# Channel-mix receptance as plain fp32 products, ahead of the key blocks

## What was changed

The four parts of mixed tokens for the receptance are made first, then those for the keys. The receptance's panel (`REC`) is no longer staged and split: it is loaded once, unsplit, into its ring slot, and the product takes the mixed tokens as they are, one plain fp32 matmul for each of 16 (block, part) pairs instead of three fp32r ones. The parts are not split into hi and lo either. The receptance stands ahead of all keys on TensorE, its PSUM banks move, and the sigmoids follow it at once. The interleaved start of the first two key blocks (`cm_first_keys`) is gone: all key blocks go through `cm_keys`. The hi and lo splits of `KEY1` take the places that `REC`'s splits had, `VAL0`'s splits move ahead of the first key block's result, and from there on the stream of raw panels is one shorter. GpSimd's addition of own rows reads as before in the diff: it is not touched.

```diff
@@ -220,10 +220,9 @@
     rl, at = fixed("cm_rl", [P, 2, OWN], F32, at)
     mx_at = k0 + KT * OWN * 4
-    cm_mx = [fixed(f"cm_mx{i}", [P, OWN], F32, mx_at + i * OWN * 4)[0] for i in range(3)]
-    cm_mx += [fixed(f"cm_mx{i + 3}", [P, OWN], F32, at - 2 * OWN * 4 + i * OWN * 4)[0] for i in range(2)]
-    assert mx_at + 3 * OWN * 4 <= k0 + 2 * KT * OWN * 4
-    CMX = len(cm_mx)
+    cm_mk, mr_at = fixed("cm_mk", [P, KT, OWN], F32, mx_at)
+    cm_mr, _ = fixed("cm_mr", [P, KT, OWN], F32, mr_at)
+    assert mr_at == k0 + 2 * KT * OWN * 4
     kv0 = at
@@ -281,8 +280,9 @@
     plain = {K: fixed("wp_k", [P, KT, D], F32, ring0 + R * SLOT + PANEL * 4)[0],
              V: fixed("wp_v", [P, KT, D], F32, ring0 + O * SLOT + PANEL * 4)[0],
              R: fixed("wp_r", [P, KT, D], F32, ring0 + R * SLOT)[0],
-             O: fixed("wp_o", [P, KT, D], F32, ring0 + O * SLOT)[0]}
-    split_order = [K, V, KEY0, REC, KEY1, VAL0, KEY2, VAL1, KEY3, VAL2, VAL3, Q0, Q1, O0, O1]
+             O: fixed("wp_o", [P, KT, D], F32, ring0 + O * SLOT)[0],
+             REC: fixed("wp_rec", [P, KT, D], F32, ring0 + (REC % RING) * SLOT)[0]}
+    split_order = [K, V, KEY0, KEY1, VAL0, KEY2, VAL1, KEY3, VAL2, VAL3, Q0, Q1, O0, O1]
     place_in_order = {n: i for i, n in enumerate(split_order)}
     ff_source = [(w, n) for w in ("w_gate", "w_up") for n in range(NI)] + [("w_down", n) for n in range(NI)]
@@ -293,7 +293,7 @@
     MAGS_TM = 6
     stream = [("w", n) for n in (K, V, KEY0)] + [("m", i) for i in range(MAGS_TM)]
-    stream += [("w", n) for n in (REC, KEY1, VAL0, KEY2)]
+    stream += [("w", n) for n in (KEY1, VAL0, KEY2)]
     AFTER_KEY = [[("m", 6)], [("w", VAL1)], [("w", KEY3)], [("w", VAL2)], [("m", 7)], [("w", VAL3)], [("m", 8)],
                  [("m", 9)], [("m", 10)], [("m", 11)], [("w", Q0)], [("w", Q1), ("w", O0)]]
...
@@ -417,7 +418,7 @@
     cm_halo = bank(4)
     cm_pT = [bank(i) for i in (5, 0, 1, 7)]
     cm_pK = [bank(4), bank(3)]
-    cm_pR = [bank(i) for i in (5, 7, 0, 1)]
+    cm_pR = [bank(i) for i in (3, 4, 5, 7)]
     cm_acc = [bank(i) for i in (0, 1, 2, 7)]
     ctx_banks = [[bank(6), bank(2)], [bank(5), bank(6)]]
     pMean = bank(6)
@@ -530,6 +531,8 @@
             sp.wait_ge(*panel_used[CK - RING])
             sp.dma_start(ctx_k[:, :, :], t["w_k"].rearrange("(k p) n -> p k n", p=P)).then_inc(ck_in, 16)
+            sp.wait_ge(*panel_used[REC - RING])
+            load_plain(REC)
             for i in range(last_mag + 1, early + 1):
                 load_raw(i)
@@ -879,7 +882,7 @@
             tm_receptance(c, 2)
             tm_receptance(c, 3)
             magnitudes(next(mags))
-            weight_high(REC)
+            weight_high(KEY1)
             for gi, (a, b) in enumerate(CM_GROUPS):
@@ -888,27 +891,25 @@
                     s.activation(cm_hp[:, j, :], xt[:, j, :], ACT.Copy,
                                  scale=cm_sc[:, 0, j:j + 1]).then_inc(cm_hp_done, 1)
-            def cm_part(n):
-
-                wait(act, cm_xlo_done, n - CMX + 1)
-
-                wait(act, cm_mx_done, n - KT + 1)
-                s.activation(cm_mx[n % CMX][:, :], cm_pT[n % KT], ACT.Copy,
-                             scale=gain[:, 3 + n // KT, n % KT:n % KT + 1]).then_inc(cm_part_done, 1)
-
-            def cm_high(n):
-                act.wait_ge(cm_mx_done, n + 1)
-                dest = cmx_hi if n < KT else k_hi[1]
-                s.activation(dest[:, n % KT, :], cm_mx[n % CMX][:, :], ACT.Copy).then_inc(cm_xhi_done, 1)
-
-            for n in range(KT + 1):
-                if n < KT:
-                    act.wait_ge(cm_T_done, n + 1)
-                    cm_part(n)
-                if n >= 1:
-                    cm_high(n - 1)
-            for n in range(KT):
-                cm_part(KT + n)
+            def cm_part(i, k):
+
+                if i == 0:
+                    act.wait_ge(cm_mx_done, k + 1)
+                s.activation((cm_mk, cm_mr)[i][:, k, :], cm_pT[k], ACT.Copy,
+                             scale=gain[:, 3 + i, k:k + 1]).then_inc(cm_part_done, 1)
+
+            def cm_high(k):
+                act.wait_ge(cm_mx_done, KT + k + 1)
+                s.activation(cmx_hi[:, k, :], cm_mk[:, k, :], ACT.Copy).then_inc(cm_xhi_done, 1)
+
+            for k in range(KT):
+                act.wait_ge(cm_T_done, k + 1)
+                cm_part(1, k)
+            for k in range(KT):
+                cm_part(0, k)
+                if k:
+                    cm_high(k - 1)
+            cm_high(KT - 1)
             def kv_take(part):
@@ -929,21 +930,17 @@
                 s.activation(k_hi[m // KT % 2][:, m % KT, :], rl[:, m % 2, :], ACT.Copy).then_inc(khi_done, 1)
-            for n in range(KT, 2 * KT):
-                cm_high(n)
-            weight_high(KEY1)
             weight_high(VAL0)
+
+            for tt in range(TT):
+                act.wait_ge(rec_done, tt + 1)
+                s.activation(gate[:, tt, :], cm_pR[tt], ACT.Sigmoid).then_inc(gate_done, 1)
+            kv_take(0)
             for m in range(IT):
                 cm_k_high(m)
                 for kind, n in AFTER_KEY[m - KT] if m >= KT else ():
                     weight_high(n) if kind == "w" else magnitudes(n)
                 if m == KT - 1:
-
-                    for tt in range(TT):
-                        act.wait_ge(rec_done, tt + 1)
-                        s.activation(gate[:, tt, :], cm_pR[tt], ACT.Sigmoid).then_inc(gate_done, 1)
-                        if tt == 1:
-                            kv_take(0)
                     weight_high(KEY2)
             s.activation(nothing[:, :], zero[:, 0:1], ACT.Exp)
@@ -1284,7 +1281,7 @@
             tm_reciprocals(c, 1)
-            weight_low(REC)
+            weight_low(KEY1)
             cm_stat = Chain(dve, cm_stats)
             stat.settle()
             for a, b in CM_GROUPS:
@@ -1304,35 +1301,33 @@
                             .broadcast_to([P, 2, KT]), ALU.mult).then_inc(cm_shift_done, 1)
             dve.wait_ge(cm_shift_done, 1)
-            def cm_low(n):
-                dve.wait_ge(cm_xhi_done, n + 1)
-                hi, lo = (cmx_hi, cmx_lo) if n < KT else (k_hi[1], k_lo[1])
-                v.tensor_tensor(lo[:, n % KT, :], cm_mx[n % CMX][:, :], hi[:, n % KT, :].bitcast(F32),
+            def cm_low(k):
+                dve.wait_ge(cm_xhi_done, k + 1)
+                v.tensor_tensor(cmx_lo[:, k, :], cm_mk[:, k, :], cmx_hi[:, k, :].bitcast(F32),
                                 ALU.subtract).then_inc(cm_xlo_done, 1)
-            def cm_mix(n):
-                i, k = n // KT, n % KT
-                dve.wait_ge(cm_part_done, n + 1)
-                a = cm_mx[n % CMX]
+            def cm_mix(i, k):
+                dve.wait_ge(cm_part_done, (1 - i) * KT + k + 1)
+                a = (cm_mk, cm_mr)[i][:, k, :]
                 v.tensor_tensor(a[:, 0:1], a[:, 0:1], cm_first[:, i, k:k + 1], ALU.add)
                 v.scalar_tensor_tensor(out=a[:, 1:OWN], in0=cm_pT[k][:, 0:OWN - 1], scalar=rest[:, 3 + i, k:k + 1],
                                        in1=a[:, 1:OWN], op0=ALU.mult, op1=ALU.add).then_inc(cm_mx_done, 1)
-            cm_mix(0)
-            cm_mix(1)
-            for n in range(2, KT):
-                cm_low(n - 2)
-                cm_mix(n)
-            cm_low(KT - 2)
-            cm_low(KT - 1)
-            for n in range(KT, 2 * KT - 1):
-                cm_mix(n)
+            for k in range(KT):
+                cm_mix(1, k)
+            cm_mix(0, 0)
+            cm_mix(0, 1)
+            cm_low(0)
+            cm_mix(0, 2)
+            cm_low(1)
+            cm_mix(0, 3)
+            cm_low(2)
+            cm_low(3)
+            weight_low(VAL0)
+
             def cm_relu(m):
                 dve.wait_ge(key_done, m + 1)
-                if m < 2:
-
-                    dve.wait_ge(cm_xlo_done, KT + m)
                 if m >= 2:
                     dve.wait_ge(klo_done, m - 1)
@@ -1349,15 +1344,6 @@
             for m in range(IT):
                 cm_relu(m)
-                if m < 2:
-                    cm_low(KT + 2 * m)
-                    if m == 0:
-                        cm_mix(2 * KT - 1)
-                    cm_low(KT + 2 * m + 1)
-                if m == 1:
-                    weight_low(KEY1)
-                if m == 2:
-                    weight_low(VAL0)
                 if m == KT:
                     weight_low(KEY2)
                 for kind, n in AFTER_KEY[m - 1 - KT] if m > KT else ():
@@ -1820,26 +1806,13 @@
                 cols = slice(m % KT * P, (m % KT + 1) * P)
                 return mm(cm_pK[m % 2], wh[:, k, cols], cmx_lo[:, k, :], start=False, stop=k == KT - 1)
-            def cm_first_keys():
-
-                pe.wait_ge(lo_done, place_in_order[KEY0] + 1)
-                pe.wait_ge(cm_shift_done, 1)
-                wh, wl = w_hi[KEY0 % RING], w_lo[KEY0 % RING]
-                for k in range(KT):
-                    pe.wait_ge(cm_xhi_done, k + 1)
-                    for m in range(2):
```

(40 more changed lines are left out.)

## The program it belongs to

```python
def _L0_attn_ref(x, ...):                 # RWKV block, B=2, T=2048, C=512, I=2048
    h = rmsnorm(x, ln1_w)                 # time mix first
    ...
    x = x + r * wkv @ W_out
    h = rmsnorm(x, ln2_w)                 # channel mix: the part that is changed
    sh = shift(h)                         # the token before
    xk = h * time_mix_k2 + sh * (1 - time_mix_k2)
    xr = h * time_mix_r2 + sh * (1 - time_mix_r2)
    k2 = jnp.square(jax.nn.relu(xk @ W_key2))      # 512 -> 2048
    r2 = jax.nn.sigmoid(xr @ W_recept2)            # 512 -> 512, the receptance
    return x + r2 * (k2 @ W_value2)                # 2048 -> 512
...
    x = x + _L0_attn_ref(_layernorm(x), ...)
    x = x + _L0_xattn_ref(_layernorm(x), ctx_768, ...)   # 16 heads over 128 context rows
    x = x + _L0_ffn_ref(_layernorm(x), ...)              # ternary weights: need the mean |w|
```

## Where the time went without the edit

| What | Number |
| --- | --- |
| Median time (3 runs) | 413.38 us |
| Profiled execution | 411.6 us, its slowest core's span 409.8 us |
| TensorE (PE) busy | 375.1 us, 92% of the span |
| VectorE (DVE) busy | 318.6 us, 78% |
| ScalarE (ACT) busy | 227.2 us, 55% |
| GpSimd (POOL) busy | 110.4 us, 27% |
| Chain that ended last | PE 51%, DVE 25%, ACT 8%, issue 7%, DMA 4% |
| Granted TensorE clock over 164.6 to 262 us | 1.00 |
| One part of the mixed tokens: ScalarE L896, VectorE L1318 | 683 ns, 743 ns |

### One profiled run, no edit

One profiled execution on the slowest core, in us unless ns is written; L12 is line 12 of the kernel. 1 busy time (PEld: TensorE's weight loads), 2 busy tenths in 40 slices (PEclk: granted clock), 3 DMA queues, 4 the chain that ended last, 5 costly groups with the idle time before them and its releaser, 6 DMA issues.

```text
span 409.8 us, 5131 instructions; the slowest of 8 cores (407.4 to 409.8 us)
## 1 busy us (share of the span) xinstructions
PE 375.1 (92%) x1810; PEld 275.8 (67%) x1810; DVE 318.6 (78%) x567; ACT 227.2 (55%) x425; POOL 110.4 (27%) x121
## 2 busy tenths in 40 slices
PE   0589899999999998999999999979987899999995
PEld 0457688888888547788888878738874458744542
DVE  4899999992999996995848066977986965888662
ACT  4476999665433406748633286042669972445571
POOL 1001135030122243000040000219768661612221
PEclk9999999999999999999999999989996989999999
DMA  8965209924037311556953999406365342000001
GB/s 171 305 190 168 67 8 254 323 104 102 0 76 243 120 26 56 150 130 207 264 145 110 294 337 276 164 0 201 109 205 179 130 120 87 1 2 0 27 26 51
DMA packets 27784, 55.58 MB, mean 136 GB/s; under 512 B 1264, under 2 KB 1648, under 8 KB 27760
## 3 DMA queue, kind: packets, MB, share of 16 engines
q1 hardware_dynamic: 27760, 55.27, 45.5%
HBM read 54.22 MB, written 1.05 MB: 135 GB/s over the span
## 4 chain that ended last, share of the span: by engine, by line
PE 51%; DVE 25%; ACT 8%; issue 7%; DMA 4%; POOL 3%; SPq 0%; POOLq 0%; DVEq 0%; ACTq 0%
PE ps L1817 6%; PE ps L1945 5%; PE ps L1998 5%; PE ps L1887 5%; PE ps L1641 4%; PE ps L1646 4%; PE ps L1642 4%; DMA raw<-in_w_down 3%; PE ps L1821 3%; PE ps L1862 3%; DVE tm_ab L1203 2%; DVE w_lo L1103 2%; PE ps L2084 2%; PE ps L1987 2%; DVE tm_xi L1224 2%
## 5 line engine op out<-in xcount | busy, mean ns | idle before, releaser
L1103 DVE TENSOR_TENSOR w_lo<-raw,w_hi 128x2048 fp32r<-128x2048 f32 x15 | 34.2, 2283 | 7.7 <-ACT w_hi L742 7.7
L1641 PE MATMUL ps<-tm_x_hi,w_hi 128*128 128x512 f32 x80 | 32.0, 400 | 1.2 <-ACT tm_x_hi L786 1.2
L1642 PE MATMUL ps<-tm_x_hi,w_lo 128*128 128x512 f32 x80 | 31.6, 395 | 0.0
L821 ACT ACTIVATE raw<-raw 128x2048 f32<-128x2048 f32 x12 | 23.0, 1913 | 15.0 <-DMA raw<-in_w_down 15.0
L742 ACT ACTIVATE w_hi<-raw 128x2048 fp32r<-128x2048 f32 x14 | 26.8, 1920 | 7.8 <-PE ps L1887 3.1
L1817 PE MATMUL ps<-cm_x_hi,w_hi 128*128 128x512 f32 x64 | 25.3, 396 | 0.4 <-DVE cm_rl L1340 0.4
L1887 PE MATMUL ps<-w_hi,cm_k_hi 128*128 128x512 f32 x64 | 25.0, 390 | 0.0
L1817 PE MATMUL ps<-cm_x_hi,w_lo 128*128 128x512 f32 x64 | 24.9, 390 | 0.0
L1887 PE MATMUL ps<-w_lo,cm_k_hi 128*128 128x512 f32 x64 | 24.9, 389 | 0.0
L1887 PE MATMUL ps<-w_hi,cm_k_lo 128*128 128x512 f32 x64 | 24.9, 389 | 0.0
L777 ACT ACTIVATE tm_mx<-ps,gain 128x512 f32<-128x512 f32 (+1 forms) x36 | 20.3, 654 | 7.4 <-PE ps L1631 7.3
(11 more groups left out here) (252 smaller groups left out, 1061.2 us busy)
## 6 DMA issues: line engine op xcount, KB each, us to landing
raw<-in_w_gate SPq DMA_DIRECT2D x8, 1024.0 KB, 6.9
raw<-in_w_up SPq DMA_DIRECT2D x8, 1024.0 KB, 6.0
raw<-in_w_down SPq DMA_DIRECT2D x8, 1024.0 KB, 7.4
raw<-in_w_key SPq DMA_DIRECT2D x5, 1024.0 KB, 8.9
raw<-in_w_value SPq DMA_DIRECT2D x5, 1024.0 KB, 7.7
tm_xi<-in_x SPq DMA_DIRECT2D x2, 1024.0 KB, 13.3
raw<-in_w_q SPq DMA_DIRECT2D x2, 1024.0 KB, 7.0
raw<-in_w_o SPq DMA_DIRECT2D x2, 1024.0 KB, 6.8
```

The source lines that it names most:

```text
L821: s.activation(w, w, ACT.Abs, accum_out=sums[:, i // NI, i % NI:i % NI + 1]).then_inc(mag_done, 1)
L1103: v.tensor_tensor(w_lo[n % RING][:, :, :], raw[home[i]][:, :, :], w_hi[n % RING][:, :, :].bitcast(F32), ALU.subtract).then_inc(lo_done, 1)
L1641: mm(out[:, 0:N[c]], w_hi[i][:, k, cols], xh[k], start=k == 0, stop=False)
L1642: mm(out[:, 0:N[c]], w_lo[i][:, k, cols], xh[k], start=False, stop=False)
```

## Timing with the edit

About level: a run takes 0.4% more time than it did.

The changed kernel takes 1.004 times the time of the kernel before (95% interval 1.0024 to 1.0056), so 413.15 x 0.004 = 1.7 us more (1.0 to 2.3 us), and about 414.8 us.

What follows compares the result with a forecast made beforehand. TensorE was taken to bound the kernel where the change acts: 3.0 us more for the plain product, less 0.8 us of small waits, made the stretch 2.2 us longer, so 415.6 us, range 413.2 to 418.2 us.

Steps and rivals of the forecast that it cites:

- Small waits: First four key blocks on TensorE: 11.66 us before, 10.88 us running freely; the change was to remove 0.8 us of waiting.
- The forecast's sum: First keys and receptance on TensorE: 13.9 + 10.9 = 24.8 us against 22.54 us before, 2.2 us longer.
- The price of a plain product: Receptance on TensorE: 0.87 us per plain product, 13.9 us for 16, 3.0 us more than the three fp32r passes.
- the four splits that each of VectorE and ScalarE loses: Splits of the receptance's mixed parts: TensorE did not wait for them, so removing them was off the path.
- the receptance panel's 2.15 us split on the chain: VectorE at 148.50 us: this split is on the chain and is replaced by an equal split of KEY1.
- The feared way to a clearly slower kernel: Unsplit panel's load delays KEY1's hi split and channel mix's start by 6 us or more: 422 us; slower by over 2%, chance 0.06.
- everything after shifts as a whole: Channel mix behind the first keys and receptance: it waits for key and value blocks and moves as a whole.

Runs made afterwards that it cites:

- the last two runs: Side by side on one chip: the unedited changed kernel, ratio 1.0052 to the kernel before, and it with three fp32r matmuls for each plain product, 0.9975.
- the first three edits: Changed kernel with three fp32r matmuls per plain product, 407.5 us; with the plain product in its old place, 411.2 us; with KEY1's split moved behind the mixed tokens, 410.3 us.

## Looking back

### Why the prediction was right

The receptance's plain fp32 products are the main cause of the longer time. They take 13.74 us of TensorE, which bounds channel mix, where the three split passes took 10.88 us: 2.86 us more. With three fp32r matmuls of the same shape put back in place of each plain one, and all else as changed, the kernel took 0.9975 times the time of the kernel before, while the changed kernel on the same chip took 1.0052 times; the matmuls alone make the difference. Small waits of about 0.8 us that the new order removes take part of it back.

- The forecast was 415.6 us, 2.2 us more than before, within 413.2 to 418.2 us. Measured is a ratio of 1.004, about 414.8 us, 1.7 us more (1.0 to 2.3). The forecast's sum holds at full clock only; at a granted clock of 0.81 the same step was 4.2 us instead of 2.86 us, and the forecast did not name the clock as a condition.
- The price of a plain product was read from time mix's plain products, 0.433 us between records and two records each, 13.9 us for 16. Measured 13.74 us in the new place. The Trainium skill, "FP8 and Floating Point Precision", "TensorE Precision Notes", gives true fp32 four passes through the array. Here one plain product took 13.74 / 16 = 0.859 us and one fp32r matmul 0.227 us, a factor of 3.8, and 1.05 and 0.2625 us at a granted clock of 0.81, a factor of 4.0, so the trace agrees or is near to it. Fewer instructions, 16 products for 48, were not less work: a plain one is dearer than the three that it replaces.
- That the first key blocks would lose their small waits of 0.8 us was right, and the trace shows it: four key blocks took 11.66 us before and 10.9 us after. The cause is the order. With the plain product left in the old place behind the keys, its start came only 0.13 us earlier, because VectorE still mixed the receptance's parts before it emptied the first key block's bank. By the chains the new order is thus a gain of about 0.7 us inside a change that loses 2.9 us. The kernels with three fp32r matmuls in the new order, 0.9 us and 0.25% faster than the kernel before, bear that out. The spans of the plain product in the old and in the new place, 411.2 us each, do not show it, but they come from different measurements. The sum, 2.86 - 0.8 = 2.1 us, is the 2.09 us by which the stretch from the first of these products to the fifth key block grew.
- That TensorE waited for none of the four splits that each of VectorE and ScalarE loses was nearly right. VectorE had 7.1 us less work in the stretch, and TensorE, which set its length, was busy for all but 0.2 us of it in both kernels. But two of VectorE's four, 0.60 and 0.68 us, stood on the chain before the change, ahead of the fourth key block; they are part of the small waits that the forecast took off under another head. With the splits gone and the order kept, the gain was the 0.13 us.
- That the receptance panel's 2.15 us split on the chain would be replaced by an equal one of KEY1 was right, at 148.72 us, 2.15 us. What such a place is worth was not sized in the forecast. With that split moved behind the mixing, the receptance's product began 0.8 us earlier, counted from the end of VectorE's last reciprocals, and spans were about 0.9 us shorter (give or take 0.7 us); VectorE then waited 1.10 us for TensorE's last output products, so most of the rest could not be had.
- The feared way to a clearly slower kernel, KEY1 late behind the unsplit panel, did not come about: KEY1's hi split began at 139.75 us, 0.21 us later than the split in its place before, and ended 7 us before VectorE came to that panel at 148.72 us.
- That everything after shifts as a whole held on the core that the forecast was read from: from the fifth key block to the end of channel mix it was 65.6 us against 65.8 us. On three of six cores at full clock TensorE had another wait of 0.5 to 1.2 us in that part, against 0 to 0.9 us before; that is not small against the 1.7 us measured, and the sum had no term for it.

### What to carry to other kernels

Where TensorE bounds a stretch, price a product by its start-to-start time in the form that it will have, from the same form elsewhere in the trace: here a plain fp32 matmul cost 0.86 us and three split ones 0.68 us, whatever the plain form saved on other engines. Price it at the clock that the kernel will be granted too: at 0.81 it was 1.05 us against 0.79 us. Judge the parts of a bundled change apart, as a better order can hide in a slower kernel. And when work leaves the chain, see that nothing of equal length is put in its place: 0.8 us of that 2.15 us was to be had.

### What the runs showed of the hardware that was not expected

- How much dearer the plain form is depends on the granted clock. At 1.00, 48 fp32r matmuls of 512 columns took 10.88 us and the 16 plain products that replace them 13.74 us, 26% more. At 0.81 they took 12.60 us and 16.80 us, 33% more. So the plain form slowed down by a factor of 1.22, about what the clock gives (1 / 0.81 = 1.23), and the fp32r form by 1.16 only. Why the fp32r form does not follow the clock in full was not tried.
- The clock granted to one and the same kernel differs between measurements. The kernel before had a mean granted clock of 0.98 to 1.00 on all cores in the first profile and a median of 413.2 us; on the chip of the last two runs it was near 0.955 and the median 424.2 us; on the chip of the first three edits some cores had 0.99 and others 0.92 in the same run, and the median was 426.7 us. Already 424.2 against 413.2 us is 2.7%, more than six times the effect studied, so only comparisons on one chip, or of cores at one clock, could carry it.
- The granted clock can fall within a stage in which TensorE's load does not change. In the last two runs, core 2, it was 1.00 from 170 to 172 us and 0.81 from 174 us on, with TensorE busy throughout and in the middle of the receptance's product, with either form of matmul. What made it fall was not tried.
